# A graph layer's scatter-add: waiting for two tables in front of every other indirect DMA instead of for one in front of each

### Which function is being tuned?

```
m  = relu(edge_attr @ W1.T + b1)          # edges 200000 x 256 -> 128
m  = relu(m @ W2.T + b2)
m  = m @ W3.T + b3
dh = segment_sum(m, src, 6250) / 30
h  = layernorm(x + dh)
h  = layernorm(h + relu(h @ d1.T + d1b) @ d2.T + d2b)
return layernorm(x + h)
```

### What does the change do?

In the loop, the first of each two scatters waits for the scatters of the block before into both tables of the pair, and the second has neither a wait nor an empty instruction in front of it. Outside of the loop all waits stay as they were. Tables, data and order of the scatters are the same.

```diff
+PAIR = 2
@@ scatter(s), on GpSimd
                 for t in range(TPB if s.base is not None else min(TPB, TILES - s.n * TPB)):
                     if s.base is None:
                         wait_for_table(s.n * TPB + t)
-                    else:
-                        after(pool, scattered[t], s.ahead(-1), 16)
+                    elif t % PAIR == 0:
+                        for other in range(t, t + PAIR):
+                            after(pool, scattered[other], s.ahead(-1), 16)
                     table = tables[TABLE_ORDER[t] if s.base is not None else table_of(s.n * TPB + t)]
-                    apart(pool)
+                    if s.base is None or t % PAIR == 0:
+                        apart(pool)
                     pool.indirect_dma_start(
                         table, bass.IndirectOffsetOnAxis(ap=dest[s.slot][:, t:t + 1], axis=0),
                         sums[s.slot][:, t, :], None, compute_op=ALU.add).then_inc(scattered[t][s.slot], 16)
```

### What does the profiler show before the change?

One profiled execution on the slowest core, in us unless ns is written; L12 is line 12 of the kernel. 1 busy time (PEld: TensorE's weight loads), 2 busy tenths in 40 slices (PEclk: granted clock), 3 DMA queues, 4 the chain that ended last, 5 costly groups with the idle time before them and its releaser, 6 DMA issues.

```text
span 3111.5 us, 45801 instructions
## 1 busy us (share of the span) xinstructions
PE 2278.0 (73%) x12069; PEld 1458.5 (47%) x12069; DVE 1582.2 (51%) x8325; ACT 844.5 (27%) x1428; POOL 2518.2 (81%) x1642
## 2 busy tenths in 40 slices
PE   6777777777777777777777777777777777777387
PEld 3544444444444444444444444444444444544265
DVE  5545454455454545444544454545454544544496
ACT  2222222222222222222222222222222222222167
POOL 4888888888888888888888888888888888888773
PEclk8888888888888888888888888888888888888699
DMA  9666666666666666666666666666666665666540
GB/s 294 117 111 103 103 110 103 110 104 109 104 109 110 103 109 105 103 110 103 110 103 110 103 110 109 104 103 110 109 104 103 110 110 97 117 103 136 104 133 34
DMA packets 294921, 345.48 MB, mean 111 GB/s; under 512 B 32883, under 2 KB 233078, under 8 KB 294262
## 3 DMA queue, kind: packets, MB, share of 16 engines
q0 software_dynamic: 225072, 102.53, 36.9%
q1 hardware_dynamic: 69702, 241.62, 24.1%
HBM read 224.02 MB, written 120.00 MB: 111 GB/s over the span
## 4 chain that ended last, share of the span: by engine, by line
DMA 46%; POOL 33%; issue 16%; DVE 3%; PE 1%; POOLq 1%; ACT 0%; SPq 0%; DVEq 0%; ACTq 0%
DMA node_sums<-sums,dest 45%; POOL node_sums L456 33%; DVE y L854 1%; DVE stats L829 1%; DMA edge_in<-edges_t 0%; POOLq L133 0%; PE h_ps L690 0%; DVE mean_var L839 0%; PE h_ps L681 0%; DVE dh_x L848 0%; ACT normed L550 0%; DMA node_sums<-x_sb 0%; DVE sums L870 0%; DVE scaled L863 0%; DVE count_now L847 0%
## 5 line engine op out<-in xcount | busy, mean ns | idle before, releaser
L456 POOL DMA_INDIRECT node_sums<-sums,dest x1563 | 2425.9, 1552 | 510.3 <-issue 353.3
L600 PE MATMUL h_ps<-edge_in,weights_sb 128*128 128x512 f32 x1564 | 976.9, 759 | 22.9 <-DMA edge_in<-edges_t 22.9
L592 PE MATMUL rows_ps<-ident,ids_now 128*128 128x128 f32 x1564 | 300.5, 325 | 724.0 <-DVE same L769 722.6
L487 ACT ACTIVATE h<-h_ps,weights_sb 128x512 f32<-128x512 f32 x391 | 268.7, 687 | 1691.8 <-PE h_ps L600 1691.8
L780 DVE TENSOR_SCALAR dest_f<-rank,trash 128x4 f32<-128x4 f32 x391 | 97.4, 249 | 1195.5 <-DMA node_sums<-sums,dest 1195.3
L592 PEld LDWEIGHTS rows_ps<-ident,ids_now 128*128 128x128 f32 x1564 | 197.2, 161 | 745.8 <-issue 723.9
L600 PEld LDWEIGHTS h_ps<-edge_in,weights_sb 128*128 128x128 f32 x1564 | 345.1, 244 | 295.0 <-issue 270.9
L612 PE MATMUL h_ps<-weights_sb,h 128*128 128x128 f32 x3128 | 469.8, 294 | 0.0
L769 DVE SCALAR_TENSOR_TENSOR same<-rows_ps,ids_now,not_before 128x128 fp32r<-128x128 f32 x1564 | 455.7, 347 | 7.5 <-PE rows_ps L592 2.6
L612 PEld LDWEIGHTS h_ps<-weights_sb,h 128*128 128x128 f32 x3128 | 395.3, 198 | 107.7 <-issue 107.7
L789 DVE TENSOR_SCALAR hot_p<-iota,ids_now 128x128 bf16<-128x128 bf16 x1564 | 428.6, 299 | 0.0
(11 more groups left out here) (79 smaller groups left out, 942.4 us busy)
## 6 DMA issues: line engine op xcount, KB each, us to landing
edge_in<-edges_t SPq DMA_DIRECT2D x391, 512.0 KB, 3.6
node_sums<-sums,dest POOLq DMA_INDIRECT x1563, 3.4
tab_in<-node_sums SPq DMA_DIRECT2D x52, 256.0 KB, 3.5
node_sums<-x_sb SPq DMA_DIRECT2D x4, 1728.0 KB, 16.3
node_sums<-x_sb SPq DMA_DIRECT2D x12, 576.0 KB, 3.7
out<-normed SPq DMA_DIRECT2D x13, 256.0 KB, 2.0
x_sb<-x SPq DMA_DIRECT2D x6, 512.0 KB, 4.4
src_sb<-src_cols SPq DMA_DIRECT2D x1, 766.0 KB, 23.3
```

The lines of the kernel that those rows point to most:

```text
L456: pool.indirect_dma_start(table, bass.IndirectOffsetOnAxis(ap=dest[s.slot][:, t:t + 1], axis=0), sums[s.slot][:, t, :], None, compute_op=A ...
L487: nc.scalar.activation(h1[s.slot % 2][:], h1_ps[s.slot % 2][:], ACT.Relu, bias=b1_sb[:, 0:1]).then_inc(h1_ready[s.slot], 1)
L592: mm = nc.tensor.transpose(rows_ps[:, t, :], ids_now[s.slot][:, 0, t:t + 1].to_broadcast([P, P]), ident[:])
L600: mm = nc.tensor.matmul(h1_ps[s.slot % 2][:], w1_sb[:, k, :], edge_in[s.slot][:, k, :], start=(k == 0), stop=(k == KC - 1))
```

### How long did it take before?

| what | us |
|---|---|
| median of 3 runs | 3114.0 (3112.71 to 3118.25) |
| span of the profiled execution | 3111.5 |
| GpSimd (POOL) busy | 2518.2 (81%) |
| TensorE (PE) busy | 2278.0 (73%) |
| VectorE (DVE) busy | 1582.2 (51%) |
| ScalarE (ACT) busy | 844.5 (27%) |
| indirect DMAs, L456, 1563 of them | 2425.9 busy, 1.552 each, 510.3 idle before them |

### Did it help?

About level: a run takes 0.35% more time than it did.

The changed kernel takes 3126.89 us (median of 5 runs, 3123.82 to 3128.92) against 3115.41 us of the kernel before: a ratio of 1.0035, 95% interval [1.0024, 1.0047]. It is slower by 11.5 us.

What follows compares the result with a forecast made beforehand. The prediction took GpSimd's scatters to bound the kernel between about 80 and 2938 us. With 0 us saved and late landings hardly showing, it summed 3114 + 1 to 3115 us, range 3055 to 3124 us.

Steps and rivals of the forecast that it cites:

- GpSimd bounds the loop: Between about 80 and 2938 us, scatters of 1.55 us start 1.85 us apart; 391 blocks of 7.41 us make 2898 us.
- Taking half of the waits and empty instructions away saves nothing: In the loop, the 0.30 us gap before each scatter belongs to the scatter itself, so 0 us saved.
- the way to the other side: Empty instruction and wait hold the next scatter back; one gap in two closes, saving 46 to 230 us; chance of faster 0.22.
- The wait for the third-back scatter allows 4.8 us: Before a pair, a landing three scatters back has 3 x 1.85 - 0.74 = 4.8 us, against a 3.4 us median.
- Landings of 5.3 to 5.5 us occur a few times; half of a dozen cost 2 to 4 us: At the pair's wait, half of a dozen late landings cost 0.3 to 0.7 us each, hardly showing in the timing.

### Why was the prediction right and wrong?

**Main cause.** The change made the kernel slower by 11.5 us (ratio 1.0035 [1.0024, 1.0047]) because the first scatter of a pair now also waits for the one three back, where before each waited only for the one four back, and about 29 times in the loop that one has not landed in time. With this wait alone added to the kernel before, and every other wait and empty instruction left in place, the ratio was 1.0038 [1.0026, 1.005], with 29 stalls of 11.8 us in sum; the changed kernel has 29 stalls of 12.3 us.

**GpSimd bounds the loop: right.** Scatters start 1.851 us apart as a median before and after. A GpSimd stall reaches the end almost one for one: 12.3 us of stalls in the loop, 13.6 us of span; 189.9 us of stalls made 190 us when the first scatter of a block also waited for the one two back.

**Taking half of the waits and empty instructions away saves nothing: right.** The forecast took the 0.30 us between scatters as the scatter's own. After the change the gap is 0.30 us also where nothing stands between two scatters, with 736 empty instructions fewer in the trace. Two details were off. Only the places where the queue waits were halved, since each block still waits for four landings. And the loop has 1472 scatters, so that its price for the way to the other side was 736 x 0.30 = 221 us and not 230; none of it came. That the gap is the scatter's own could be read from the trace before: the gap did not depend on whether one or three waits stood in it, and a start from an idle engine came 0.7 us after the empty instruction, not 0.28 us. The Trainium skill, Perfetto Trace Analysis, "DMA Instruction — SWDGE (GPSIMD)", puts it so that the sequencer goes on to the next instruction once the present one is pushed into the wait queue; this trace agrees: the gap is the same 0.30 us with and without an empty instruction and its wait in the queue.

**The wait for the third-back scatter allows 4.8 us: right.** 26 of the 29 held-back scatters started 0.72 or 0.84 us after the landing, where the forecast had taken 0.74 us, so the allowance was 4.83 or 4.71 us.

**"Landings of 5.3 to 5.5 us occur a few times; half of a dozen cost 2 to 4 us": the step that failed.** This term of the sum was mis-sized: it stood in the sum as 1 us, and it measured 11 to 12 us, 12.3 us by the stalls of the changed kernel. The landings had been taken from the 25 longest pieces of the chain of waits, which show five of 5.3 us or more in the loop: the one of the earlier trace rows and these, in the same view (start us, us, what):

```profile
380.93 5.39 DMA node_sums<-sums,dest
...
1792.32 5.51 DMA node_sums<-sums,dest
...
2099.79 5.33 DMA node_sums<-sums,dest
...
2859.19 6.30 DMA node_sums<-sums,dest
```

The chain follows one path. Among the 1450 scatters the same trace has 21 landings of 5.3 us or more, and 79 over 4.8 us. The new waits look at the second and the fourth scatter of each block: of those, 66 landings exceed their allowance, by 20.3 us in sum. 17 of them are of 5.3 us or more and make 14.2 us of it, where the forecast had six of 0.3 to 0.7 us. Cases of 0.1 to 0.5 us above the allowance, which the forecast left out by starting at 5.3 us, make another 4.9 us. Both omissions show in the changed kernel too: 12 of its 29 stalls, 8.0 of the 12.3 us, follow landings of 5.3 us or more, and 17 shorter ones make the rest. For the same reason the range ended too low, at 3124 us.

Why 12 and not 20 us came is for the most part a matter of which trace is counted. Two landings of 7.5 and 6.3 us, at 2855 and 2859 us beside a load of x for the node stage, make 4.2 of the 20.3 us. Laid over the landings of the trace of before, with each stall moving all later starts, the rule "a start is the later of the last start + 1.85 us and each landing waited for + 0.72 or 0.84 us" gives 18.3 us as an estimate. Over the landings of the one other trace with full loads and no wait nearer than four back, that of the kernel with empty instructions added in the source, it gives 12.4 us; over the changed kernel's own landings it gives 12.6 us, against 12.3 us measured. So one trace foretells this loss only to some 6 us. Whether the added waits themselves also thin out the late landings stays open.

**Why landings are late.** The forecast said nothing on it. With edge loads of 64 KB instead of 512 KB, landings over 4.8 us went from 79 to 4 in the loop, and the changed kernel took 3114.36 us against 3113.07 us of the kernel before with the same short loads. The Trainium skill, DMA: Bandwidth & Descriptors, "SWDGE vs HWDGE vs iDMA", says that software-made and hardware-made descriptors feed different queues inside each DMA engine, which takes turns between them; the turns themselves show in no run here. The trace of before agrees in so far as late landings lie beside load packets: between 1.5 and 5 us after the scatter's start, 38 of them started on average for landings under 3.6 us, 139 for those of 4.4 to 4.8 us and 150 for those over 4.8 us.

### What carries over to other kernels?

When waits are merged, ask first whether the sequencer's work was on the path at all (is the gap the same with one wait and with three?). Then look at what each remaining wait looks back at: merging two waits into the earlier one moves the other closer to what it waits for. Price a closer wait by the whole distribution of the landings against the allowance (distance in starts, less the time from landing to start), not by the median or by the list of longest pieces. A tail of 5% of landings was the whole result here. And before an added instruction is said to cost nothing, see that the trace has it.

### What did the runs show of the hardware?

- An indirect DMA of 128 rows occupies GpSimd for 1.55 us and the next starts 0.30 us later, both with an empty instruction and its wait in the queue between the two and with nothing there.
- A scatter that is held back by a landing starts 0.72 us after it, or 0.84 us, in 26 of the 29 stalls of the changed kernel. So a landing that lies less than 0.7 us ahead of the due start already delays it.
- Landings of an indirect DMA take 3.2 to 3.4 us as a median, and between 115 and 2850 us, beside 512 KB loads, up to 5.6 us in the kernel before and 6.4 us in the changed one; with 64 KB loads the largest in the same stretch was 3.8 us in both.
- A stall that a late landing causes can be put down to "issue" in the timeline, where the landing lies 0.7 us ahead of the start (26 of 29).
- Empty instructions without a wait can be missing from a trace: with four instead of one in front of each scatter of the loop, it had the same 45,801 instructions. Whether they ran was not settled.
